# Loads by pairs of tiles, and a new order of small work at the start, the first maxima and the last block of a macaron layer

## The edit

The first loads and variances go by quarters (two tiles of either batch) instead of by chunks. GpSimd's gate split waits for four normalized tiles; ScalarE's and VectorE's early work is reordered; the first gate product issues its high terms before it waits for the low ones, and the last early pair's router product stands behind unit 0. Two maxima and ScalarE's last normalizations move forward in the attention's front. In the last block, the first half of the last projection moves from the attention into the block, the router product behind the projection; four warming products take the place of six; the first gate and the last down product go high terms first; and the last unit's rounding and low part are reordered. Semaphore counts of the later variances are one batch higher, which is cut below.

```diff
+def product_highs_first(pe, out, w, x, highs, lows, count):
+    pe.wait_ge(highs, count)
+    for k, ((w_hi, w_lo), (x_hi, _)) in enumerate(zip(w, x)):
+        pe.matmul(out, w_hi, x_hi, start=(k == 0), stop=False)
+        pe.matmul(out, w_lo, x_hi, start=False, stop=False)
+    pe.wait_ge(lows, count)
+    for k, ((w_hi, _), (_, x_lo)) in enumerate(zip(w, x)):
+        mm = pe.matmul(out, w_hi, x_lo, start=False, stop=(k == len(w) - 1))
+    return mm
...
-        load_x(0)
-        load_x(2)
+        def load_pairs(quarter):
+            for b in range(BATCH):
+                at = slice(b * JT + 2 * quarter, b * JT + 2 * quarter + 2)
+                sp.dma_start(x_sb[:, at, :], x_tiles[:, at, :]).then_inc(x_in[quarter * BATCH], 16)
+        for quarter in range(2):
+            load_pairs(quarter)
...
-            if c == 0 and m == 0:
-                pe.wait_ge(n.lo_done, EARLY_PAIRS)
...
-            product3(pe, gate_ps[:, u % 2, :], gate_weight(m), tokens).then_inc(gate_ready, 1)
+            if u == 0:
+                product_highs_first(pe, gate_ps[:, 0, :], gate_weight(0), tokens, n.hi_done, n.lo_done, EARLY_PAIRS
+                                    ).then_inc(gate_ready, 1)
+            else:
+                product3(pe, gate_ps[:, u % 2, :], gate_weight(m), tokens).then_inc(gate_ready, 1)
...
-        rows_product(EARLY_PAIRS - 1)
         for u in range(UNITS_ALL):
             unit(u)
+            if u == 0:
+                rows_product(EARLY_PAIRS - 1)
...
+        normalize(2)
         weights.round_on_scalar(act, "gate0")
-        for q in range(2):
-            normalize(q + 2)
-            high_parts(q)
+        high_parts(0)
+        normalize(3)
+        routes_out(0)
+        high_parts(1)
+        high_parts(2)
         weights.round_on_scalar(act, "up0")
-        for q in range(2, EARLY_PAIRS):
-            high_parts(q)
-            routes_out(q - 2)
-        for j in range(EARLY_PAIRS - 2, EARLY_PAIRS):
-            routes_out(j)
+        high_parts(3)
+        routes_out(1)
+        routes_out(2)
         weights.round_on_scalar(act, "late0")
...
+            if u == 0:
+                routes_out(EARLY_PAIRS - 1)
...
+        pool.wait_ge(n.xn_done, 2 * PAIR_TILES)
         split("gate0")
         split("up0")
         split("late0")
...
+        def look_at_pairs(quarter):
+            v.wait_ge(x_in[quarter * BATCH], 32)
+            for j in (2 * quarter, 2 * quarter + 1):
+                for t in tiles_of(j):
+                    statistics(t)
+            v.wait_ge(keep["stats_done"], 4 * (quarter + 1))
+            variances_on_vector(v, n, stats, lambda a: pairs_across(a, quarter), quarter)
...
-        look(0)
-        look(2)
         counted = TILES // 2
-        v.wait_ge(keep["stats_done"], counted)
-        variances_on_vector(v, n, stats, lambda a: tiles_across(a, 0), 0)
+        for quarter in range(2):
+            look_at_pairs(quarter)
         normalize(0)
         normalize(1)
...
         copy_full(0)
         copy_full(1)
-        for q in range(2):
+        low_parts(0)
+        for q in range(2, EARLY_PAIRS):
+            copy_full(q)
+        for q in range(1, EARLY_PAIRS):
             low_parts(q)
-            copy_full(q + 2)
-        low_parts(2)
         look(1)
-        low_parts(3)
...
-MAXIMA_BEHIND = {("rows", 5): ((0, 0),), ("query", 2): ((0, 1),), ("query", 3): ((0, 2),), ("turn", 0): ((0, 3),),
+MAXIMA_BEHIND = {("query", 1): ((0, 0), (0, 1)), ("rows", 5): ((0, 2),), ("query", 2): ((0, 3),),
                  ("turn", 1): ((0, 4),), ("key", 6): ((1, 0),), ("query", 4): ((1, 2),)}
...
-            elif (g, st) == (FINISH_AT + 2, 2):
-                pe.wait_ge(projection.columns_done, QT + 1)
-                for i in range(QT, MINE_TILES):
-                    projection.product_on_tensor(pe, i, (0,), max_ps[:, 1, i % QT, :])
...
-            if (kind, i) == ("query", 2):
+            if (kind, i) == ("rows", 5):
                 for q in range(2):
                     t = LAST * CT + 2 * q
                     normalize_on_scalar(act, norm, keep["x"], JT + 2 * LAST + q, (t, t + 1), 3)
...
-    WARM_BEHIND_PROJECTION = 6
+    WARM_BEHIND_PROJECTION = 4
...
-            product3(pe, gate_ps[:, u % 2, 0:OWN], gate_weight(u), tokens).then_inc(gate_ready, 1)
+            if u == 0:
+                product_highs_first(pe, gate_ps[:, 0, 0:OWN], gate_weight(0), tokens, mine.hi_done, mine.lo_done,
+                                    BATCH + BATCH).then_inc(gate_ready, 1)
+            else:
+                product3(pe, gate_ps[:, u % 2, 0:OWN], gate_weight(u), tokens).then_inc(gate_ready, 1)
...
+            if u == UNITS - 1:
+                pe.wait_ge(hidden_hi_done, u + 1)
+                for t in range(OWN // P):
+                    x_hi = hidden_hi[:, u % SPLIT_RING, t * P:(t + 1) * P]
+                    pe.matmul(out_ps[:, t, 0:DIM], x_hi, w_hi, start=False, stop=False)
+                    pe.matmul(out_ps[:, t, 0:DIM], x_hi, w_lo, start=False, stop=False)
+                pe.wait_ge(hidden_lo_done, u + 1)
+                for t in range(OWN // P):
+                    pe.matmul(out_ps[:, t, 0:DIM], hidden_lo[:, u % SPLIT_RING, t * P:(t + 1) * P], w_hi, start=False,
+                              stop=True).then_inc(out_ready, 1)
+                return
...
+        pe.wait_ge(project.columns_done, QT + 1)
+        project.product_on_tensor(pe, OWN_TILE, (0,), attn["max_ps"][:, 1, OWN_TILE % QT, :])
         turn_out(pe, LAST_GROUP)
-        rows_product(0, up_ps[:, 1, :])
+        project.product_on_tensor(pe, OTHER_TILE, (0,), attn["max_ps"][:, 1, OTHER_TILE % QT, :])
...
+        rows_product(0, up_ps[:, 1, :])
         keep_warm(WARM_BEHIND_PROJECTION)
...
-        pe.wait_ge(mine.lo_done, BATCH + BATCH)
...
-        routes_out(0, up_ps[:, 1, :])
         for i in SECOND_BATCH:
             project.copy_on_scalar(act, i + QT - 1, project.columns[:, i % QT, 1, :], mix_ps[:, OTHER_TILE - i, 0:P])
+        routes_out(0, up_ps[:, 1, :])
...
         for u in range(UNITS):
+            if u == UNITS - 1:
+                round_hidden(u - 1)
             gate_tanh(u)
...
-            if u:
+            if 0 < u < UNITS - 1:
                 round_hidden(u - 1)
...
         for u in range(UNITS):
+            if u == UNITS - 1:
+                low_part(u - 1)
             unit(u)
-            if u:
+            if 0 < u < UNITS - 1:
                 low_part(u - 1)
```

More of the change, by code:

```diff
@@ L953, in _ @@
         for quarter in (0, 1):
-            deviations_on_gpsimd(pool, n, power, lambda a, q=quarter: pairs_across(a, q), 0)
+            deviations_on_gpsimd(pool, n, power, lambda a, q=quarter: pairs_across(a, q), quarter)
+        pool.wait_ge(n.xn_done, 2 * PAIR_TILES)
         split("gate0")
@@ L962, in _ @@
                 for quarter in (2, 3):
-                    deviations_on_gpsimd(pool, n, power, lambda a, q=quarter: pairs_across(a, q), 1)
+                    deviations_on_gpsimd(pool, n, power, lambda a, q=quarter: pairs_across(a, q), 2)
                 split("up1")
@@ L970, in _ @@
                 c = u // UNITS - 1
-                deviations_on_gpsimd(pool, n, power, lambda a, c=c: tiles_along(a, c), 2 + c)
+                deviations_on_gpsimd(pool, n, power, lambda a, c=c: tiles_along(a, c), 3 + c)
             if step_beside(u, (4, 5)) is not None:
@@ L1176, in _ @@
                 v.wait_ge(keep["stats_done"], TILES + (c + 1) * CT)
-                variances_on_vector(v, n, stats, lambda a, c=c: tiles_along(a, c), 2 + c)
+                variances_on_vector(v, n, stats, lambda a, c=c: tiles_along(a, c), 3 + c)
             if post_step(u, POST_XN) is not None:
@@ L1182, in _ @@
                 v.wait_ge(keep["stats_done"], counted + TILES // 2)
-                variances_on_vector(v, n, stats, lambda a: tiles_across(a, 1), 1)
+                variances_on_vector(v, n, stats, lambda a: tiles_across(a, 1), 2)
             if u == FILL_AT:
@@ L1582, in _ @@
     def _(pool):
-        deviations_on_gpsimd(pool, norm, keep["minus_half"][:, :], lambda a: tiles_along(a, LAST), 2 + LAST)
+        deviations_on_gpsimd(pool, norm, keep["minus_half"][:, :], lambda a: tiles_along(a, LAST), 3 + LAST)
         for c in (2, 3):
@@ L2062, in look_at_last @@
             v.wait_ge(keep["stats_done"], 2 * TILES)
-            variances_on_vector(v, norm, keep["stats"], lambda a: tiles_along(a, LAST), 2 + LAST)
+            variances_on_vector(v, norm, keep["stats"], lambda a: tiles_along(a, LAST), 3 + LAST)
         for kind, i in FRONT:
@@ L2231, in down @@
             piece = (u if u < FT else u - FT + 12) // 2
-            pe.wait_ge(hidden_lo_done, u + 1)
             at = slice(u % 2 * DIM, (u % 2 + 1) * DIM)
             w_hi, w_lo = weights.late_hi(piece)[:, at], weights.late_lo(piece)[:, at]
+            if u == UNITS - 1:
[9 more added lines that the diff above has]
+                return
+            pe.wait_ge(hidden_lo_done, u + 1)
```

(2 more changed lines are left out.)

## What the kernel has to compute

```python
x = L0_attn_x                                   # (2, 1024, 256)
x = x + 0.5 * ffn(layernorm(x))
x = x + attention(layernorm(x))                 # 16 heads of 16, LoRA on q, k, v, o
x = x + 0.5 * ffn(layernorm(x))

def ffn(x):
    queries = (x @ W_q).reshape(2, n, 64)
    routing = einsum('tnd,tdk->tnk', queries, keys)          # 64 keys, top 8 of each side
    scores, pk = top_k(all pairs of the two top 8, 8)        # 8 of 512 experts
    ew = silu(einsum('nh,nkh->nk', x, down_embed[indices])) * softmax(scores)
    return (silu(x @ gate_w) * (x @ up_w)) @ down_w + einsum('nk,nkh->nh', ew, up_embed[indices])
```

## The kernel as it stood

| what | us |
|---|---|
| median of 3 runs | 404.78 |
| the profiled execution's own time | 402.93 |
| its span on the slowest core | 401.1 (all cores 396.4 to 401.1) |
| TensorE busy | 380.6 (95%) |
| VectorE busy | 282.7 (70%) |
| ScalarE busy | 181.9 (45%) |
| GpSimd busy | 122.3 (30%) |
| last weight load of the first gate product, 128x512 | starts at 25.78 with the first up product's |
| last early pair's router product, 8 matmuls | 1.13, from 23.05 |
| key store in the attention's front | 10.56, in the chain that ended last |

### Profiler output for the unedited kernel

How to read it: one execution, slowest core, us unless ns; L and a number is a source line. 1 busy time by engine, 2 the same in 40 slices (tenths; PEclk the granted TensorE clock), 3 DMA queues, 4 the chain that set the end, 5 groups by cost and what they waited for, 6 DMA issues and landing times.

```text
span 401.1 us, 7744 instructions; the slowest of 8 cores (396.4 to 401.1 us)
## 1 busy us (share of the span) xinstructions
PE 380.6 (95%) x2900; PEld 323.3 (81%) x2900; DVE 282.7 (70%) x622; ACT 181.9 (45%) x387; POOL 122.3 (30%) x171
## 2 busy tenths in 40 slices
PE   7689999999999999999999998799999999998996
PEld 6677898988898878988899996567777777776895
DVE  2679999887688977898854767756665556344785
ACT  1555666323243232333233536444665667762332
POOL 0459761041001325004201008003426424872320
PEclk9699999999999999999999999999999999999999
DMA  7910231043000100001215039670660003210000
GB/s 198 288 28 27 55 112 31 0 134 130 2 0 3 52 2 10 18 1 54 95 64 191 21 99 244 217 261 4 212 210 2 2 2 96 82 38 1 2 2 28
DMA packets 17622, 30.23 MB, mean 75 GB/s; under 512 B 1968, under 2 KB 9520, under 8 KB 17584
## 3 DMA queue, kind: packets, MB, share of 16 engines
q1 hardware_dynamic: 14720, 20.82, 16.7%
q10 hardware_dynamic: 2672, 8.39, 6.3%
q0 software_dynamic: 192, 0.52, 0.5%
HBM read 18.98 MB, written 10.75 MB: 74 GB/s over the span
## 4 chain that ended last, share of the span: by engine, by line
PE 79%; DVE 11%; DMA 4%; issue 2%; ACT 2%; POOL 1%; SPq 0%; DVEq 0%; ACTq 0%
PE front_ps L1801 6%; PE ffn_gate_ps L49 6%; PE ffn_gate_ps L51 6%; PE ffn_gate_ps L50 6%; PE ffn_out_ps L751 5%; PE ffn_out_ps L752 5%; PE ffn_out_ps L753 5%; PE front_ps L1836 5%; PE ffn_up_ps L51 4%; PE ffn_up_ps L49 4%; PE ffn_up_ps L50 4%; DMA k_stack<-wide_blocks 3%; DVE maxima L2009 2%; DMA x_sb<-in_x 2%; PE front_ps L1695 2%
## 5 line engine op out<-in xcount | busy, mean ns | idle before, releaser
L849 ACT ACTIVATE ffn_tanh<-ffn_gate_ps 128x512 f32<-128x512 f32 x48 | 28.7, 598 | 109.5 <-PE ffn_gate_ps L51 109.5
L1098 DVE SCALAR_TENSOR_TENSOR ffn_gated<-ffn_tanh,ffn_gate_ps 128x512 f32<-128x512 f32 x48 | 32.8, 684 | 34.2 <-ACT ffn_tanh L849 34.1
L751 PE MATMUL ffn_out_ps<-block,ffn_hidden_hi 128*128 128x256 f32 x192 | 55.5, 289 | 0.1
L1918 ACT ACTIVATE probs<-front_ps 128x480 f32<-128x480 f32 (+1 forms) x96 | 46.5, 525 | 17.4 <-PE front_ps L1801 15.6
L753 PE MATMUL ffn_out_ps<-block,ffn_hidden_lo 128*128 128x256 f32 x192 | 53.6, 279 | 0.0
L752 PE MATMUL ffn_out_ps<-block,ffn_hidden_hi 128*128 128x256 f32 x192 | 53.6, 279 | 0.0
L2009 DVE TENSOR_REDUCE maxima<-max_ps 128x2 f32<-128x1024 f32 x32 | 38.8, 1221 | 15.5 <-PE max_ps L1749 15.1
L1089 DVE TENSOR_TENSOR ffn_hidden_lo<-ffn_hidden,ffn_hidden_hi 128x512 fp32r<-128x512 f32 x48 | 39.7, 826 | 0.1
L931 POOL TENSOR_TENSOR ffn_mix<-ffn_row_exp,ffn_expo 128x512 f32<-128x512 f32 x16 | 16.4, 1045 | 76.1 <-DVE ffn_row_exp L1064 76.0
L751 PEld LDWEIGHTS ffn_out_ps<-block,ffn_hidden_hi 128*128 128x128 f32 x192 | 36.0, 188 | 2.3 <-issue 1.0
L752 PEld LDWEIGHTS ffn_out_ps<-block,ffn_hidden_hi 128*128 128x128 f32 x192 | 36.1, 188 | 0.9
(11 more groups left out here) (330 smaller groups left out, 980.7 us busy)
## 6 DMA issues: line engine op xcount, KB each, us to landing
k_stack<-x_sb SPq DMA_DIRECT2D x12, 256.0 KB, 2.4
k_stack<-wide_blocks SPq DMA_DIRECT2D x12, 256.0 KB, 7.4
x_sb<-in_x SPq DMA_DIRECT2D x4, 512.0 KB, 9.0
k_stack<-v_rows SPq DMA_DIRECT2D x4, 512.0 KB, 5.7
x<-x_sb SPq DMA_DIRECT2D x4, 512.0 KB, 3.7
wide_blocks<-k_stack SPq DMA_DIRECT2D x1, 2048.0 KB, 9.0
k_pack<-k_stack ACTq DMA_DIRECT2D x1, 2048.0 KB, 12.1
ffn_xhi<-k_stack ACTq DMA_DIRECT2D x1, 2048.0 KB, 9.0
```

The costliest lines, as they stand in the source:

```text
L751: pe.matmul(out_tile(tt), x_hi, w_hi, start=False, stop=False)
L1098: v.scalar_tensor_tensor(out=gated[:, :], in0=tanh[:, u % 2, :], scalar=1.0, in1=gate_ps[:, u % 2, :], op0=ALU.add, op1=ALU.mult).then_inc ...
L1918: act.activation(probs[:, step % PROBS, j, 0:width, :], score_ps[:, n % RING, 0:width * QUERIES].rearrange("p (i q) -> p i q", i=width), A ...
```

## Measured

New time over old: 0.9858, so faster.

The kernel takes 399.78 us (median of 4 runs, 399.23 to 400.96) against 405.12 us for the kernel before in the same job (4 runs, 404.02 to 406.42). By the medians it is faster by 5.34 us; the ratio of the runs is 0.9858, with a 95% interval of [0.9815, 0.9900]. Runs in which a die had a lower clock throughout are left out of every median and ratio here, and since the kernel before took 405.12, 403.91 and 405.13 us in the three jobs that were timed, kernels of different jobs are compared through it.

The account below looks back on a forecast made before the run. TensorE was taken to bound the kernel, 380.6 of 401.1 us busy. Start 2.6, maxima 1.2 and last block 0.3 + 0.5 + 0.3 made 4.9 us, less 0.4, giving 400.3 us, range 398.4 to 402.8.

Parts of the forecast that it names:

- the forecast's 2.6: Start: up products, before begun behind 25.78, follow the up split near 22.3; 3.5 us won less 0.9 makes 2.6 us.
- Normalizing about 1 us sooner by pairs: Start: the first pair's variance is made while the second loads, so normalizing starts an estimated 1 us sooner.
- With GpSimd held back, nearly twice as fast: Start: the four normalizations, 3.41 us while GpSimd begins the gate split, run nearly twice as fast with GpSimd held back.
- The up split then ends the wait: Start: with high products able to go near 20.5, the up split, near 22.3, ends the wait.
- it stays near 22.3: Start: the up split's end stays near 22.3 (19.93 + 2.36), because ScalarE reaches its rounding no sooner.
- the way to a slower kernel: Start: gate rounding behind one normalization, its split behind all four; both splits and first up product some 3 us later, 406.5 us.
- Less 0.9 for the pair product moved behind: Start: 0.9 us taken off the 3.5 us won, for the pair product that moved behind.
- The maxima's 1.2 us: Attention's first maxima: two moved into VectorE's idle holes of 1.53 and 1.31 us win an estimated 1.2 us.
- up to the key store that follows: Attention's first maxima: the point up to which the two moved maxima were estimated to win 1.2 us.
- The high products first at the gate: Last block: high products first win about 0.5 of the 1.02 us wait; about 0.3 of 0.71 at the last down product.
- about 0.3 us sooner: Last block: taking the two early products off TensorE lets the last mix start about 0.3 us sooner.
- The 0.4 us taken off for VectorE's backlog in the first chunk: Sum: 0.4 us deducted from 4.9 us for gains that meet VectorE's backlog in the first chunk.

## Looking back

### Why the total came in, and which steps of it did not

**The main cause is the new order of the start.** The kernel takes 399.78 us in place of 405.12. With the whole start put back, and nothing else, it takes 402.98 us: 3.20 us of the 5.34. The forecast, 400.3 us, had 2.6 us there.

**Where the start's gain comes from.** A high part is an activation as ScalarE rounds it, a low part what VectorE subtracts for the rest; the first gate product needs four of each. Three things moved it from 22.41 to 20.25 us in the mean of the cores, 2.16 us. The fourth high part starts 0.44 us sooner (19.95 to 19.51). The last low part ends 1.45 us behind that start in place of 2.40, 0.95 less, as VectorE no longer takes the next tiles' statistics (1.40 us on the slowest core) ahead of it. And the gate product, whose high terms now go first, starts 0.71 us ahead of the low part's end in place of 0.06 behind it, 0.77 us. The up product moved by 1.81 us in the mean (23.91 to 22.10), so that by an estimate from these numbers 1.81 - 0.44 - 0.95 = 0.42 us of the 0.77 are left there: VectorE's order weighs more than the high terms first. This is arithmetic on the traces; the whole new order was undone together, and how much of the kernel's 3.20 us belongs to each piece, or to the pair product behind unit 0, was not tried singly.

**Why 3.20 us.** From one execution to the next the same start differs by up to 1.3 us, and the profiled execution of the kernel after was the latest of the five with the new order. In the mean of these five the first up product starts at 21.38 us, in the two with the old start at 23.99, 2.6 us later; on the latest core it is 22.81 and 26.27, 3.5 us. The kernel's time is that of its slowest core, and 3.20 lies between. That the forecast's 2.6 meets the mean is in part luck: it was worked out on the slowest core, where 3.5 us were won, and took off 0.9 that was not lost. It also counted from 25.78 us, where the up product's first weights are loaded; its first matmul starts at 26.00.

**"Normalizing about 1 us sooner by pairs" came near, and brought no time that the runs show.** The four normalizations start at 11.30 in the mean against 11.64; over the four profiled executions with pairs and the four with chunks it is 10.97 against 11.75, 0.78 us sooner. Yet with loads and variances by chunks again the kernel takes 399.12 us, no more than with pairs.

**"With GpSimd held back, nearly twice as fast" held where there was a collision, but alone it gave no gain that can be told.** Four normalizations took 3.41 to 3.50 us on three cores and 1.38 on the other five; the step took the slowest core's for the kernel's. With the old start put back it reached four cores, on two of them in the small operation behind the normalizations (2.31 us in place of 0.16), and these four were the slowest at the end. After, the four take 1.38 on all cores. The kernel before with that wait alone takes 403.15 us against 403.91, ratio 0.9979 [0.9948, 1.0009], which leaves room for up to 2.1 us; so its share in the start's gain stays open.

**"The up split then ends the wait" held, "it stays near 22.3" did not.** The split of the up weight ended at 22.29 on the slowest core before. In the mean of the cores it moved from 20.89 to 22.03, 1.14 us later (0.4 in the mean of the five executions with the new order), and the up product now waits for it. This is the mechanism that was named as the way to a slower kernel, at 1.1 us at most and not 3. It cost less than the earlier low part and the high terms first won. The price put on that way, 406.5 us, doesn't follow from its 3 us either: added to the forecast they make 403.3.

**"Less 0.9 for the pair product moved behind" was not seen.** From first up product to the attention's front (the turn of the core's own tokens there) it takes 210.02 us before and 210.09 after, with the extra product in it.

**The maxima's 1.2 us never reached the end: this step failed.** Its first half was right: from the front's first turn to the turn of the first maxima the mean falls from 16.47 to 14.56 us. What failed is "up to the key store that follows": the store was not moved, and what had been hidden behind VectorE came out. The seventh key product may only be rounded when the fifth key's store has landed; TensorE's wait there grew from 0.86 to 3.69 us in the mean, 2.83 us against the 1.91 won. (The key store of 10.56 us in the chain before starts at 254.34 us and is a later one.) With the maxima put back, the stretch from the front's first turn to the last own tile's turn in the last block takes 134.01 us against 133.88, and the kernel 399.88 us, with a ratio of 0.9879 [0.9844, 0.9913] whose interval overlaps that of the change, 0.9858 [0.9815, 0.9900]. So it is the stretch, more than the timed runs, that shows no gain. With the maxima kept and the fifth key's store issued ahead of four small loads (236.27 in place of 238.84 on one core) the wait is 0.70 us, the stretch 131.32 us and the time 397.69, 2.09 us lower by the medians, though the intervals of the ratios overlap (0.9834 [0.9787, 0.9880]). The granted clock fell with the longer wait (0.81 and 0.68 of full in two stretches of 10 us, 0.89 and 0.94 with the store first), but the stretch got shorter by 2.56 us where the wait got shorter by 2.99, so the wait is enough to account for it.

**The last block was mis-sized, not misjudged.** The high products first at the gate won 0.46 us (from own tile's turn to gate product 1.46 to 1.00; 0.5 forecast) and at the end 0.32 us (gate product to first output store 27.04 to 26.72; 0.3 forecast). The last mix "about 0.3 us sooner" was the term of the wrong size: counted from the last product that keeps TensorE busy ahead of it, the mix starts 1.62 us on in place of 2.68, 1.06 sooner, and the own tile's turn comes 9.05 us on in place of 10.11 on every core. The projection products that left this place take 1.13 us, and nearly all of that had stood on the path. Together it is 1.84 us in the trace. With the whole block put back the kernel takes 400.48 us where the kernel before takes 403.91: 3.43 us are won in place of 5.34, 1.91 less, which agrees. The intervals of the ratios overlap a little (0.9918 [0.9885, 0.9951] against 0.9858 [0.9815, 0.9900]), so the timed runs by themselves don't prove it.

**The sum.** 3.20 for the start, nothing for the maxima and 1.84 for the last block make 5.04 of the 5.34 us measured; forecast were 2.6 + 1.2 + 1.1 less 0.4. The total was close because a start and a last block that were taken too small made up for maxima that were lost. The 0.4 us taken off for VectorE's backlog in the first chunk has no counterpart: the way from first up product to front is as long as before to within 0.07 us.

### What to carry to other kernels

Before adding up what an engine wins by filling its holes, look for the transfer that frees the next buffer: an engine that gets there sooner only waits longer unless the store ahead of that buffer is issued sooner too, and small loads that can wait do not belong in front of it. Where a product of several terms waits for its last operand, look at what stands ahead of that operand on the engine that makes it, and issue the terms that have theirs first; here both moved the product, and loading earlier brought no time that the runs show. A collision seen on the slowest core should be looked up on all of them before it is priced for the kernel.

### What the runs showed of the hardware

The same four normalizations of VectorE (128x256 each) took 3.41 to 3.50 us where GpSimd's split of 2.35 us started 0.90 to 1.01 us into them, and 1.38 us where it started behind them or from 1.01 us in. On core 4 before:

```profile
13.26 2.35 POOL L269 TENSOR_TENSOR wide_blocks<-ffn_sums,wide_blocks 128x1024 fp32r<-128x1024 f32 x1
```

The normalizations ran there from 12.35 to 15.76, around a split from 13.26 to 15.61. The excess, 3.41 - 1.38 = 2.03 us, fell on one of the four alone: it took 2.44 us, from 13.3, and each of the others 0.41. So VectorE stood still for most of the split rather than ran slower. Where the split started late in them, on two cores with the start put back, they took 1.38 us, the split 2.45 and 2.57, and the next operation of VectorE, on 128x4 numbers, 2.31 in place of 0.16, ending as the split ends. The Trainium skill, "SBUF — State Buffer", section "Who interferes with whom", says that the two engines share a pair of ports as an exclusive lock, that tensor_scalar can take it, and that whoever comes second blocks fully; the trace agrees, with 2.44 against 0.41 us for the one normalization.

The issue of four small loads took SyncE's queue from 236.49 to 238.80, 2.31 us, and the last part of the key store behind them landed 13.12 us after its issue, while the DMA engines' busy share was 0.81 from 235 to 245 us and 1.01, at 299 GB/s, from 245 to 255 us. With the store issued first the stretch around it took 2.56 us less, and the kernel 0.88 to 2.09 us less by the timed runs, according to whether it is compared through the kernel before or directly.

Behind TensorE's wait of 5.12 us the granted clock was 0.68 of full from 255 to 265 us, a mix of its two levels (1.2 and 2.4 GHz), with the engine busy throughout (10.00 of 10.00 us). Before, it was 0.83 on core 4 from 257 to 267 us, behind waits of under 1 us at this product. What the lower clock itself cost here the runs do not part from the wait.
